# First attention layer: scores computed in both orientations, operands spread from SBUF to SBUF

## Chip, cores and metric

The kernel runs on one core of one Trainium2 chip. The metric is the device time of one launch, in microseconds, smaller being better; a kernel's figure is the median of three runs.

## What is computed

There are 32 sequences of 128 tokens with 128 features, and two layers. Each layer adds a cross attention on a context and then a feed-forward part, both after a layer norm:

```python
x = x + xattn0(layernorm(x), ctx, mask)      # 16 heads of 8
x = x + moe(layernorm(x))                    # 8 experts, the best 2 of each token
x = x + xattn1(layernorm(x), ctx, mask2)     # 16 heads of 64
x = x + ffn(layernorm(x))                    # 128 -> 512 -> 128
# xattn0, for one sequence and head:
scores = q @ k.T / sqrt(8)                   # 128 queries x 128 keys, masked keys at -1e8
out = softmax(scores) @ v                    # the heads side by side, then @ Wo.T + bo
```

## The kernel before

The engines run fixed programs that are ordered by hand and tied by semaphores. There are four stretches: the first attention with the routing (some 340 us), keys of the second layer computed ahead (13 us), the experts' tiles (135 us), and the second layer (450 us). The change concerns the first.

In the first stretch every engine has a function `step0(n, p)` that is unrolled at both ends and looped in between by `over_steps`, for n from -3 to 35. A step holds pieces of several sequences, so that the work of one hides the delays of another: scores of n, transposes of n - 1, weighted values and output of n - 2, routing of n - 3 and n - 4, projections of n + 2. Each engine takes its pieces strictly in the order written, and the order differs from engine to engine.

Queries and keys are split into a high and a low part, so that a product in the fast 32-bit format (fp32r) keeps precision. A head has 8 features and 4 pairs of parts, hence 32 rows. DVE forms the parts (L909 to L918, L864), ACT one of them (L687). The parts reach their rows through DRAM: SP writes the keys' parts (L448) and the queries' (L456) to a scratch tensor, and one step later reads the keys back into the diagonal blocks of `KBD` (L442, four transfers) and the queries into `QS` (L444). A unit g of 4 heads is then one matmul with 512 columns (L1138), after a bf16 matmul that writes the mask into the bank (L1135). Queries are on the partitions, so DVE takes the row maximum along the free axis (`row_max`, L840), ACT the exponentials with their sums, one head at a time (L641, an ACTIVATE and an ACTIVATION_READ_ACCUMULATOR each), PE transposes 16 blocks of 128x128 (`transpose_unit`, L1120), and DVE (L851) and ACT (L655) copy two banks each to SBUF. PE multiplies by the values (L1145, 16 matmuls on column halves). The reciprocal sums go through POOL (`RB`, L551), a transpose (L1230) and ACT (`RTS`), and DVE applies them (L943); PE projects out (L1176), DVE adds to `X` (L876), and norm and routing follow. POOL does the norm's power (L294, L297), keeps the rows (L562) and issues two indirect scatters for each sequence (L566). The second layer's values are projected beside this, 2 matmuls of 512 columns (L1213, L1245), and stored to DRAM by SP (L452).

After the last step PE transposes the contexts for the keys ahead (L1259).

Of the kernel before, what the change touches and what calls it, by code (L numbers as in the profile page):

```python
# [14 lines left out]
NB = 32  # L31
# [3 lines left out]
NU = NH // G  # L35
DH0 = P // NH
# [12 lines left out]
FILL0 = 1e8  # L49
FILL1 = 1e6  # L50


def bf16_parts(value):

    import numpy as np
    parts, rest = [], np.float32(value)
    for _ in range(3):
        bits = np.array([rest], np.float32).view(np.uint32)
        part = ((bits + 0x7FFF + ((bits >> 16) & 1)) & 0xFFFF0000).astype(np.uint32).view(np.float32)[0]
        parts.append(float(part))  # L60
        rest = np.float32(rest - part)
    return parts
# [20 lines left out]

def exists(m):

    return not isinstance(m, int) or 0 <= m < NB


def loads(m, p):

    return 8 * (m - p) + 16


def is_sequence(k, m):

    return isinstance(m, int) and m == k
# [19 lines left out]
def build(nc, x, ctx_in, mask_keys, mask_queries, wq0, bq0, wk0, bk0, wv0, bv0, wo0, bo0,  # L116
          gate_w, moe_w1, moe_w2, wq1, wkv1, wout1, bout1, ffn_w1, ffn_b1, ffn_w2, ffn_b2, out, c_dram, xs, ys):
    ctx = ExitStack()
    with ctx:
# [6 lines left out]
        v_dram = nc.dram_tensor("second_layer_values", (NB, P, INNER), FP32, kind="Internal").ap()  # L126
        ctx.enter_context(nc.allow_non_contiguous_dma(reason="small bias and weight layouts"))
        bank = [ctx.enter_context(nc.psum_tensor(f"bank{i}", [P, 512], FP32)) for i in range(8)]
        S_BANK, T_BANK = bank[0:2], bank[2:4]
        Y_BANK = (bank[4], bank[5], bank[6], bank[4])  # L130
        M_BANK, M2_BANK = bank[7], bank[5]
        O_BANK = bank[4][:, 3 * P:4 * P]
        FILL_BANK = bank[6]
# [3 lines left out]
        ones3 = sb("ones3", [P, P], BF16)  # L137
        one1 = sb("one1", [1, 1])
# [14 lines left out]
        patt = sb("patt", [1, P])  # L153
        pcol = sb("pcol", [P, 1])
        brow_f = sb("brow_f", [1, 2, 3, P])
        brow_b = sb("brow_b", [1, 2, 3, P], BF16)
        brow = sb("brow", [P, 2, P], BF16)
        out_bias = sb("out_bias", [P, 2, P])
        mk_bc = sb("mk_bc", [P, NB * P], U8)
        mk3 = sb("mk3", [P, NB * P], U8)  # L160
        mk_rows = sb("mk_rows", [P, NB * P], BF16)
# [5 lines left out]
        VZ = YT[:, :, 0:PAIRS, :].rearrange("p a k (m w) -> p a (k m) w", w=DH1)  # L167
# [7 lines left out]
        w1 = sb("w1", [P, NE, HC * P])  # L175
        w2 = sb("w2", [P, NE, HC, P])
# [13 lines left out]
        QC, KC, PARTS = QF[:, 0, 0, :], QF[:, 1, 0, :], HF[:, 0, :, :]  # L190
# [6 lines left out]
        RTS = sb("RTS", [P, P])  # L197
        RB = sb("RB", [P, P])
# [4 lines left out]
        PTC = w1[:, 0:NU, :]  # L203
# [78 lines left out]
        def norm_dve_stats(dve, s, prev_x, m, p):  # L282

            if prev_x is not None:
                wait(dve, prev_x, m + 1)
# [1204 lines left out]
```

## Time and profile before

| | us |
|---|---|
| median of 3 runs (lowest 944.79, highest 948.67) | 947.89 |
| the profiled execution | 945.56 |
| its span, first to last instruction | 943.9 |
| PE busy over the span | 892.3 |
| ACT, DVE, POOL busy | 692.6, 670.9, 446.2 |

Engines: PE is the matrix engine (PEld its weight loads), DVE the vector engine, ACT the scalar engine, POOL GpSimd, and SP issues most DMAs (SPq). In a timeline a row has the start, the time until the last of its instructions ended, engine, line of the code, operation, and output<-input by the program's names, with partitions x elements. Instructions of one engine overlap: what an instruction costs its engine is read from its start to the next one's start, and the printed duration is an upper bound. "[0.15 <-X]" is idle time ahead of the row and what ended it.

### The profile page before, as it was taken

Reading aid. Unit: us, or ns where it says so; the run is one execution under the profiler, and the core shown is the slowest. Engines: PE = TensorE matmul, PEld = TensorE weight load, DVE = VectorE, ACT = ScalarE, POOL = GpSimd, SP = SyncE. Lnnn points to the kernel's source line nnn. Section 1 sums busy time; section 2 is a strip of 40 time slices with the busy share of each in tenths; the row PEclk is TensorE's granted clock in tenths of the full one; section 3 lists DMA queues with packets and bytes.
Section 4 is the critical chain, followed back from the end, with each engine's and each line's share of the span. In section 5 each row is a group of like instructions: output and inputs, shape, how many; then the busy total and the mean of one; then the engine's idle time right before and its main releaser. Section 6 shows DMA issues by size and latency. Waiting matters only on the chain. (4 is left out here: it accounts for less than half of the span.)

```text
span 943.9 us, 30049 instructions
## 1 busy us (share of the span) xinstructions
PE 892.3 (95%) x8399; PEld 788.4 (84%) x8399; DVE 670.9 (71%) x2149; ACT 692.6 (73%) x2690; POOL 446.2 (47%) x739
## 2 busy tenths in 40 slices
PE   3899999999999979999996899999999999999996
PEld 2577777777777769999996799999999999999995
DVE  5689999989898862222225788887778778777873
ACT  1799999999998933333335999978878887887782
POOL 4024444444443461111116777766666666666542
PEclk9899999999999979999998999999999999999998
DMA  3776667766667421222221122212111211211110
GB/s 117 226 213 217 208 222 223 221 208 224 218 213 229 138 72 61 69 72 67 67 101 23 58 63 64 71 44 68 61 55 51 67 61 39 67 61 63 37 52 9
DMA packets 113590, 103.87 MB, mean 110 GB/s; under 512 B 11793, under 2 KB 100659, under 8 KB 113526
## 3 DMA queue, kind: packets, MB, share of 16 engines
q1 hardware_dynamic: 106626, 88.81, 29.9%
q0 software_dynamic: 6112, 13.90, 4.8%
q8 instruction: 29, 0.48, 0.2%
q10 hardware_dynamic: 788, 0.39, 0.2%
q14 instruction: 35, 0.29, 0.1%
HBM read 56.53 MB, written 46.53 MB: 109 GB/s over the span
## 5 line engine op out<-in xcount | busy, mean ns | idle before, releaser
L641 ACT ACTIVATE PR<-PR,nmx 128x128 f32<-128x128 f32 x512 | 198.1, 390 | 4.9 <-DVE nmx L840 2.5
L641 ACT ACTIVATE PR<-bank,nmx 128x128 f32<-128x128 f32 x512 | 182.1, 384 | 8.1 <-issue 7.6
L334 POOL TENSOR_TENSOR PR<-PR,rden 128x512 f32<-128x512 f32 x128 | 133.6, 1044 | 94.4 <-DVE rden L845 94.3
L1120 PE MATMUL bank<-ident,PR 128*128 128x128 f32 x1024 | 156.4, 276 | 3.9 <-POOL PR L334 1.5
L1120 PEld LDWEIGHTS bank<-ident,PR 128*128 128x128 f32 x1024 | 118.8, 141 | 47.5 <-issue 36.6
L641 ACT ACTIVATION_READ_ACCUMULATOR PR<-bank,nmx 128x1 f32 x512 | 114.5, 224 | 0.0
L1330 PE MATMUL bank<-XCT,wqk 128*128 128x128 f32 x864 | 109.7, 281 | 0.4 <-ACT XCT L629 0.4
L732 ACT ACTIVATE H<-bank 128x512 f32<-128x512 f32 x70 | 41.8, 597 | 90.5 <-PE bank L1305 90.5
L1330 PEld LDWEIGHTS bank<-XCT,wqk 128*128 128x128 f32 x864 | 102.4, 195 | 3.4 <-ACT XCT L629 0.6
L840 DVE TENSOR_REDUCE nmx<-bank 128x4 f32<-128x512 f32 x128 | 86.6, 677 | 15.0 <-PE bank L1138 14.3
L641 ACT ACTIVATION_READ_ACCUMULATOR PR<-PR,nmx 128x1 f32 x512 | 96.8, 189 | 0.0
L840 DVE TENSOR_REDUCE nmx<-PR 128x4 f32<-128x512 f32 x128 | 85.8, 671 | 3.9 <-ACT PR L648 3.9
L648 ACT ACTIVATE PR<-bank,fill_q 128x512 f32<-128x512 f32 x128 | 85.2, 676 | 1.7 <-PE bank L1345 1.7
L1003 DVE COPY YT<-bank 128x512 f32<-128x512 f32 x108 | 72.7, 681 | 19.1 <-PE bank L1330 19.1
L599 POOL DMA_INDIRECT QF<-expert_outputs,gidx x64 | 65.4, 1022 | 35.8 <-POOL gidx L596 25.3
L294 POOL TENSOR_SCALAR veps<-mv 128x1 f32<-128x1 f32 x128 | 28.4, 222 | 110.2 <-DVE mv L310 98.2
L297 POOL TENSOR_TENSOR rstd<-veps,expo 128x1 f32<-128x1 f32 x128 | 73.0, 570 | 14.5 <-POOL veps L294 7.8
L581 POOL DMA_DIRECT2D expert_outputs<-PR x35 | 19.0, 542 | 120.4 <-DVE PR L994 120.4
L1138 PE MATMUL bank<-KBD,QS 128*128 128x512 f32 x128 | 75.6, 590 | 0.0
L566 POOL DMA_INDIRECT expert_inputs<-wide,scat_idx x64 | 65.9, 1030 | 16.9 <-issue 10.1
L1305 PE MATMUL bank<-PR,w 128*128 128x128 f32 x560 | 68.4, 276 | 0.5 <-DVE PR L986 0.5
L1312 PE MATMUL bank<-w,H 128*128 128x128 f32 x560 | 68.3, 275 | 0.0
(192 smaller groups left out, 2083.5 us busy)
## 6 DMA issues: line engine op xcount, KB each, us to landing
second_layer_values<-wide SPq DMA_DIRECT2D x32, 512.0 KB, 3.2
wide<-second_layer_values SPq DMA_DIRECT2D x32, 512.0 KB, 3.3
expert_outputs<-HF SPq DMA_DIRECT2D x32, 256.0 KB
expert_outputs<-HF SPq DMA_DIRECT2D x64, 128.0 KB, 1.9
KBD<-expert_outputs SPq DMA_DIRECT2D x128, 64.0 KB
QS<-expert_outputs SPq DMA_DIRECT2D x32, 256.0 KB
PR<-expert_inputs SPq DMA_DIRECT2D x36, 128.0 KB, 2.1
expert_outputs<-PR POOLq DMA_DIRECT2D x35, 128.0 KB, 2.0
```

Source lines behind the costliest of these rows:

```text
L297: nc.gpsimd.tensor_tensor(rstd[:, p, :], veps[:, p, :], expo[:], ALU.pow).then_inc(s["rstd"], 1)
L334: nc.gpsimd.tensor_tensor(unit, unit, rden[:, p, G * g:G * g + G].unsqueeze(2).broadcast_to([P, G, P]), ALU.mult).then_inc(s["nm"], 1)
L566: nc.gpsimd.indirect_dma_start(xs, bass.IndirectOffsetOnAxis(scat_idx[:, p, k:k + 1], 0), XK[:, p, :], None).then_inc(rt[f"sc{p}"], 16)
L641: last = nc.scalar.activation(PR[:, g, j * P:(j + 1) * P], scored, ACT.Exp, bias=nmx[:, p, h:h + 1], accum_out=den[:, p, h:h + 1])
L648: nc.scalar.activation(PR[:, g, :], S_BANK[g % 2][:], ACT.Identity, bias=fill_q[:, bass.ds(m, 1)]).then_inc(c["sh"], 1)
L840: nc.vector.tensor_reduce(nmx[:, p, G * g:G * g + G], scored.rearrange("p (j k) -> p j k", j=G), AXX, ALU.max, negate=True).then_inc(s["mx ...
L1003: nc.vector.tensor_copy(YT[:, p, G * g:G * g + G, :].rearrange("p h s -> p (h s)"), Y_BANK[g][:]).then_inc(c["yc"], 3 if g == 2 and early( ...
L1120: last = nc.tensor.transpose(T_BANK[g % 2][:, j * P:(j + 1) * P], PR[:, g, j * P:(j + 1) * P], ident[:])
L1138: mm(S_BANK[g % 2][:], QS[:, p, g, :], KBD[:, p, g, :, :].rearrange("p j s -> p (j s)"), start=False, stop=True, skip_group_check=True).th ...
L1305: last = mm(bank[k][:, i * P:(i + 1) * P], w1[:, e, i * P:(i + 1) * P], XT[:, k, :], start=True, stop=True)
L1312: last = mm(bank[4 + k][:, 0:P], H[:, k, i, :], w2[:, e, i, :], start=(i == 0), stop=(i == HC - 1))
L1330: last = mm(Y_BANK[g][:, j * P:(j + 1) * P], wqk1[:, 1 - g // 2, chunk * P:(chunk + 1) * P], XCT[:, p, 1 - g // 2, :], start=True, stop=True)
```

## The change

It rewrites the first stretch and its ends.

- Heads go in 6 units of 3 (the last has 1). The parts lie in `PARTS`, 4 rows of 1 KB on a partition (a key and a query row in each), and six DMAs, `spread_parts`, put each on its own partition of `KQ`, from SBUF to SBUF. Three more DMAs (`read_blocks`) copy the keys into the diagonal blocks of `KBD`; one reads the mask from DRAM into row 96 (`read_mask`), which replaces the mask's matmul.
- `scores0` gives scores with queries on the partitions; DVE takes only their maximum from them (`row_max0`). PE transposes the negated maxima (`turn_tops`), ACT and DVE split them in two parts (`top_high`, `top_low`), and two DMAs (`move_tops`) put these into rows 96 and 97 of `QBD`, the diagonal blocks of queries, which ACT fills (`query_blocks`, three copies on 32 partitions).
- `turned_scores` computes the scores again with keys on the partitions and the maximum subtracted, from `KS` (a dense copy of the keys by POOL, `dense_keys`) and `QBD`. ACT's exponentials (`exponentials0`, 6 instead of 16, without accumulators) give what the 16 transposes and 4 copies gave. The sums come from columns of ones in the values; they are transposed with the output (`turn_sums`, 2 transposes), DVE normalises, and PE transposes back (`turn_normalised`).
- POOL takes over the keys' parts (`key_high`, `key_low`) and adds the output bias (`add_bias`), which had been two small matmuls.
- The pipeline is deeper: n runs from -5 to 38. Scores of m start in step m and end in m + 1, turned scores and values come in step m + 2 (values as PE's last item of the step), output in m + 4, routing ends in m + 7.
- Half of the experts' weights load after the first layer (8 DMAs of 256 KB, waited for at expert 4); the first two values and gather indices of the second layer are fetched during the experts.

PE's order in a step: output n - 4; scores n - 1 units 2, 3; key and query projection n + 1; sums turned n - 3; rows turned; unit 4; turned scores n - 2 units 0, 1; half of the second layer's values; unit 5; counts; turned unit 2; normalised rows turned n - 3; turned 3; other half; maxima turned n - 1; turned 4; logits; turned 5; first-layer value projection and scores n units 0, 1; inputs n + 2 transposed; weighted values n - 2. DVE's: norm of n - 6; maximum 1 of n - 1; routing; output added n - 4; maxima 2, 3; masked keys n + 1; sums; normalise n - 3; query low part; maximum 4; places; copy of the turned rows; maximum 5; next rows; `top_low` n - 1; logits and slots; norm of n + 4; maximum 0 of n. POOL's: key parts n + 1; power; bias; variances, power; dense keys n; rows kept; two scatters. SP's: values stored n; context n + 3; mask n; blocks n; spread n + 1; maxima moved n - 1; weights.

The core of the diff:

```diff
-            KBD = first_layer.enter_context(nc.sbuf_tensor("KBD", [P, 2, NU, G, P], FP32R))
-            QS = first_layer.enter_context(nc.sbuf_tensor("QS", [P, 2, NU, P], FP32R))
+            KBD = first_layer.enter_context(nc.sbuf_tensor("KBD", [P, 2, NH, P], FP32R))
+            KQ = first_layer.enter_context(nc.sbuf_tensor("KQ", [P, 2, NG, 2, P], FP32R))
+            KS = first_layer.enter_context(nc.sbuf_tensor("KS", [P, 2, NG, P], FP32R))
+            PARTS = first_layer.enter_context(nc.sbuf_tensor("PARTS", [P, 2, 4, 2, P], FP32R))
+            QBD = first_layer.enter_context(nc.sbuf_tensor("QBD", [P, 2, NH, P], FP32R))
...
-                    wait_apart(sp, (a["kw"], 16 * (n + 2)), (a["s"], NU * (n)))
-                    for j in range(G):
-                        rows = spread(q, 1).rearrange("(g j x) s -> j x g s", g=NU, j=G)[j]
-                        sp.dma_start(KBD[32 * j:32 * j + 32, q, :, j, :].bitcast(FP32), rows).then_inc(a["bd"], 16)
-                    wait_apart(sp, (a["qw"], 32 * (n + 2)), (a["s"], NU * (n)))
-                    sp.dma_start(QS[:, q, :, :].bitcast(FP32),
-                                 spread(q, 0).rearrange("(g x) s -> x g s", g=NU)).then_inc(a["qs"], 16)
...
+                for g in range(NG):
+                    count = heads_of(g)
+                    sp.dma_start(KQ[0:32 * count, p, g, :, :].bitcast(FP32),
+                                 PARTS[DH0 * HG * g:DH0 * (HG * g + count), p, :, :, :].bitcast(FP32)).then_inc(a["sp"], 16)
...
+                for j in range(HG):
+                    count = NG if j == 0 else NG - 1
+                    sp.dma_start(KBD[32 * j:32 * j + 32, p, j::HG, :].bitcast(FP32),
+                                 KQ[32 * j:32 * j + 32, p, 0:count, 0, :].bitcast(FP32)).then_inc(a["bd"], 16)
...
+                sp.dma_start(KBD[96:97, p, :, :].bitcast(FP32),
+                             mask_dram[bass.ds(m, 1), :].unsqueeze(1).broadcast_to([1, NH, P])).then_inc(a["mw"], 16)
...
+                for i in range(2):
+                    sp.dma_start(QBD[96 + i:97 + i, p, :, :].bitcast(FP32), TOP[:, i, :].bitcast(FP32)).then_inc(a["tw"], 16)
...
+            def key_high(m, p):
+                wait_apart(pool, (a["kc"], m + 1), (a["sp"], 16 * NG * (m - 1)))
+                nc.gpsimd.tensor_copy(PARTS[:, p, 0::2, 0, :], KC.unsqueeze(1).broadcast_to([P, 2, P])).then_inc(a["kh"], 1)
...
+                wait_apart(pool, (a["kh"], m + 1))
+                nc.gpsimd.tensor_tensor(PARTS[:, p, 1::2, 0, :], KC.unsqueeze(1).broadcast_to([P, 2, P]),
+                                        PARTS[:, p, 0::2, 0, :].bitcast(FP32), ALU.subtract).then_inc(a["kl"], 1)
...
+                nc.gpsimd.tensor_copy(KS[:, p, :, :], KQ[:, p, :, 0, :]).then_inc(a["ks"], 1)
...
+                nc.scalar.activation(PARTS[:, p, 0:2, 1, :], KQ_BANK[:, P:2 * P].unsqueeze(1).broadcast_to([P, 2, P]),
+                                     ACT.Identity, bias=bqk[:, 0:1]).then_inc(a["qh"], 1)
...
+                rows, count = slice(32 * j, 32 * j + 32), NG if j == 0 else NG - 1
+                nc.scalar.activation(QBD[rows, p, j::HG, :], KQ[rows, p, 0:count, 1, :], ACT.Copy).then_inc(a["qb"], 1)
...
+                count = heads_of(g)
+                nc.scalar.activation(PT[p][:, HG * g:HG * g + count, :],
+                                     ST_BANK[g % 2][:, 0:count * P].rearrange("p (j s) -> p j s", j=count), ACT.Exp,
+                                     bias=fill_k[:, bass.ds(m, 1)]).then_inc(a["e"], 1)
...
+            def query_low(m, p):
+                dve.wait_ge(a["qh"], m + 1)
+                wait(dve, a["sp"], 16 * NG * (m - 1))
+                nc.vector.scalar_tensor_tensor(PARTS[:, p, 2:4, 1, :], KQ_BANK[:, P:2 * P].unsqueeze(1).broadcast_to([P, 2, P]),
+                                               bqk[:, 0:1], PARTS[:, p, 0:2, 1, :].bitcast(FP32),
+                                               ALU.add, ALU.subtract).then_inc(a["ql"], 1)
...
+            def top_low(m):
+                dve.wait_ge(a["th"], m + 1)
+                wait(dve, a["tw"], 32 * m)
+                nc.vector.tensor_tensor(TOP[:, 1, :], TOP_BANK, TOP[:, 0, :].bitcast(FP32), ALU.subtract).then_inc(a["tl"], 1)
...
+                    wait_apart(pe, (a["bd"], 48 * (m + 1)), (a["mw"], 16 * (m + 1)))
+                wait(pe, a["mx"], NG * m + g - 1)
+                count = heads_of(g)
+                mm(S_BANK[g % 2][:, 0:count * P], KQ[0:97, p, g, 1, :],
+                   KBD[0:97, p, HG * g:HG * g + count, :].rearrange("p j s -> p (j s)"),
+                   start=True, stop=True).then_inc(a["s"], 1)
...
+            def turn_tops(m, p):
+                pe.wait_ge(a["mx"], NG * (m + 1))
+                nc.tensor.transpose(TOP_BANK, nmx[:, p, :], ident[:]).then_inc(a["top"], 1)
...
+                wait(pe, a["e"], NG * m + g - 1)
+                count = heads_of(g)
+                mm(ST_BANK[g % 2][:, 0:count * P], KS[0:98, p, g, :],
+                   QBD[0:98, p, HG * g:HG * g + count, :].rearrange("p j s -> p (j s)"),
+                   start=True, stop=True).then_inc(a["st"], 1)
```

## Rows read from the trace of the kernel before

**Rows 1.** The page's second part: busy tenths in 40 slices of 23.6 us.

```profile
PE   3899999999999979999996899999999999999996
DVE  5689999989898862222225788887778778777873
```

**Rows 2.** Stretches: span, busy PE, PEld, DVE, ACT, POOL, granted clock, DMA.

```profile
212.00:236.00 24.00, 23.84 (x211) 18.33 (x209) 22.04 (x87) 21.91 (x101) 10.87 (x20) 1.00 0.69 224
519.00:543.00 24.00, 20.87 (x233) 19.00 (x234) 18.87 (x47) 23.42 (x86) 17.85 (x25) 1.00 0.18 57
```

**Rows 3.** PE's value matmuls of sequences 0, 28 and 31, and the first matmul behind the steps.

```profile
41.37 1.97 PE L1145 MATMUL bank<-YT 128*64 128x128 f32 x32
...
309.08 1.97 PE L1145 MATMUL bank<-YT 128*64 128x128 f32 x32
...
330.90 1.97 PE L1145 MATMUL bank<-YT 128*64 128x128 f32 x32
...
341.20 0.31 PE L1254 MATMUL bank<-ident,mq_f 32*128 32x32 f32 x1
```

**Rows 4.** PE's timeline inside one step.

```profile
200.70 0.38 PE L1135 MATMUL bank<-mk_rows,ones 128*128 x1
...
201.15 1.02 PE L1245 MATMUL bank<-wv,XCT 128*128 128x512 f32 x2
202.01 0.60 PE L1120 MATMUL bank<-ident,PR 128*128 128x128 f32 x4
202.44 0.38 PE L1135 MATMUL bank<-mk_rows,ones 128*128 x1
...
203.06 1.97 PE L1145 MATMUL bank<-YT 128*64 128x128 f32 x32
204.96 0.66 PE L1120 MATMUL bank<-ident,PR 128*128 128x128 f32 x4
```

**Rows 5.** DVE's timeline over the same step, from one norm to the next.

```profile
200.12 0.28 DVE L308 BATCH_NORM_STATS2 stats<-X 128x6 f32 x1
...
200.89 0.17 DVE L897 TENSOR_REDUCE slot_f<-picked 128x16 f32 x1 [0.15 <-DVE picked L894]
...
204.40 0.69 DVE L840 TENSOR_REDUCE nmx<-bank 128x4 f32<-128x512 f32 x1
205.01 0.68 DVE L851 COPY YT<-bank 128x512 f32<-128x512 f32 x1
205.61 0.34 DVE L302 TENSOR_SCALAR XN<-X,mv,rstd 128x128 f32 x1
205.86 0.28 DVE L943 TENSOR_TENSOR OT<-bank,RTS 128x128 f32<-128x128 f32 x1
...
209.70 0.28 DVE L308 BATCH_NORM_STATS2 stats<-X 128x6 f32 x1
```

**Rows 6.** ACT's timeline: two copies of 512 columns.

```profile
202.03 0.65 ACT L655 ACTIVATE YT<-bank 128x512 f32<-128x512 f32 x1
202.51 0.66 ACT L662 ACTIVATE wide<-bank 128x512 f32<-128x512 f32 x1
```

**Rows 7.** POOL: the page's group of the second layer; a scatter.

```profile
L334 POOL TENSOR_TENSOR PR<-PR,rden 128x512 f32<-128x512 f32 x128 | 133.6, 1044 | 94.4 <-DVE rden L845 94.3
...
203.20 1.10 POOL L566 DMA_INDIRECT expert_inputs<-wide,scat_idx  x1 [0.20 <-POOL wide L562]
```

**Rows 8.** SP's issues, and the page's DMA table (us to landing last).

```profile
208.81 1.78 SPq L442 DMA_DIRECT2D KBD<-expert_outputs  x4
...
second_layer_values<-wide SPq DMA_DIRECT2D x32, 512.0 KB, 3.2
...
expert_outputs<-HF SPq DMA_DIRECT2D x64, 128.0 KB, 1.9
```

**Rows 9.** POOL and DVE at one moment of the second layer.

```profile
513.12 1.03 POOL L334 TENSOR_TENSOR PR<-PR,rden 128x512 f32<-128x512 f32 x1
...
513.17 1.07 DVE L302 TENSOR_SCALAR XN<-X,mv,rstd 128x128 f32<-128x128 f32 x1 [0.26 <-POOL rstd L297]
```

More of the change, by code:

```diff
@@ L49 @@
 FILL0 = 1e8
+MASK_ROW = 1e4
 FILL1 = 1e6
[L53 to L62, printed above, removed]
+AHEAD0, BEHIND0 = 5, 7
+LOOP0 = 2 * ((BEHIND0 + 2) // 2)
+KQ0, KC0, VAL0 = -1, -1, 2
+FIRST0, LAST0 = -AHEAD0, NB - 1 + BEHIND0
 def over_steps(engine, step, first, last, ahead, behind=2, between=None, every=3):
@@ L563, in step0 @@
[L563 to L571 removed]
+            over_steps(pool, step0, FIRST0, LAST0, AHEAD0, BEHIND0 + 1)
@@ L688, in step0 @@
[L688 to L696 removed]
+                    query_blocks(n, p, 0)
@@ new lines, in normalise @@
+            def normalise(m, p):
+                dve.wait_ge(a["rd"], m + 1)
+                wait(dve, a["tt"], m)
+                for t in range(2):
+                    first = OUT_BANK[:, DH1 * t:DH1 * t + 1]
+                    rows = bass.AP(first.tensor, first.offset, [first.ap[0], [P + 32, 2], [DH0, G], [1, DH0]])
+                    last = nc.vector.tensor_tensor(
+                        ON[:, DH1 * t:DH1 * t + DH1].rearrange("p (r j d) -> p r j d", r=2, j=G), rows,
+                        rden[:, p, PAIRS * t:PAIRS * t + PAIRS].rearrange("p (r j) -> p r j", r=2).unsqueeze(3)
+                        .broadcast_to([P, 2, G, DH0]), ALU.mult)
+                last.then_inc(a["on"], 1)
@@ new lines, in step0 @@
+                if exists(n - 3):
+                    read_turned(n - 3, q)
+                if exists(n - 7):
+                    picked_places(n - 7)
+                if exists(n - 1):
+                    row_max0(n - 1, q, 5)
+                if exists(n - 7):
+                    next_rows(n - 7)
+                if exists(n - 1):
+                    top_low(n - 1)
+                if exists(n - 6):
+                    read_logits(n - 6)
+                if exists(n - 7):
+                    slots(n - 7)
@@ new lines, in values0, with turn_sums @@
+            def values0(m, p):
+                pe.wait_ge(a["e"], NG * (m + 1))
+                pe.wait_ge(a["vc"], m + 1)
+                for h in range(NH):
+                    k, t = h // 2, h % 2
+                    last = mm(OV_BANK[DH1 * t:DH1 * t + DH1, P * (k // G):P * (k // G) + P], VZ[:, p, h, :], PT[p][:, h, :],
+                              start=(k % G == 0), stop=(k % G == G - 1))
+                last.then_inc(a["pv"], 1)
+            def turn_sums(m):
+                pe.wait_ge(a["ou"], m + 1)
+                for r in range(2):
+                    last = nc.tensor.transpose(OUT_BANK[:, r * P:(r + 1) * P], OU[:, r, :], ident[:])
+                last.then_inc(a["ut"], 1)
@@ new lines, in step0 @@
+                if exists(n + 1):
+                    project_v1(n + 1, q, 0)
+                if exists(n - 1):
+                    scores0(n - 1, q, 5)
+                if exists(n - 7):
+                    wait(pe, rt["xct"], upto(n - 6))
+                    if isinstance(n, int):
+                        wait(pe, a["ou"], upto(n - 3))
+                        wait(pe, rt["lgc"], upto(n - 7))
+                        wait(pe, rt["next"], upto(n - 8))
+                    counts(n - 7)
+                if exists(n - 2):
+                    turned_scores(n - 2, p, 2)
```

993 lines of the change are left out of this document (570 added, 423 removed).

## Prediction

> **What bounds the kernel now.** I read the page's slices first [rows 1]. Over the first 13 slices, some 300 us, PE stands at nine tenths or more nearly throughout, and DVE at eight or nine: two engines are close to full, so neither alone can be blamed. The table by stretches sharpens this [rows 2]: in its first line, 24 us in the middle of the first layer, PE is busy 23.84, DVE 22.04, ACT 21.91, POOL only 10.87, at the granted clock 1.00; its second line has 1.00 also where PE is busy 20.87 of 24, so I cost no change of the clock. Next I look for the length of a step. The value matmuls of sequence 0 start at 41.37 and those of sequence 28 at 309.08 [rows 3]: 28 steps of 9.56 us. The last three take 21.8 together, and 10.3 more pass from the last values to the first matmul behind the steps.
>
> Inside a step [rows 4] PE runs from matmul to matmul. The reader should see that no row there waits for a DMA, though every operand goes through DRAM: the trip is hidden by the pipeline. So **leaving DRAM out gains nothing by itself**; what counts is how much work each engine has in a step. DVE [rows 5] needs 9.58 from one norm (200.12) to the same norm of the next sequence (209.70), with almost no wait for others, but with waits for its own results like the 0.15 at 200.89. PE and DVE are thus both at the step's length, and a step becomes shorter only if both get less to do.
>
> The sum is made against the profiled execution: 945.6 us, of which 943.9 are the span. The median lies 2.3 above it, inside the spread of the three runs, and I make no correction.
>
> **PE, part by part.** Four transposes take 0.43 (202.01 to 202.44), 0.11 each; a mask's and a score's matmul together 0.45 (200.70 to 201.15), 0.44 us for each 1000 columns [rows 4]. Removed are 17 transposes (16 of the probabilities, one of the sums), 1.83; four mask matmuls of 512 columns, 0.90; two small bias matmuls, 0.11. Added are the turned scores, again 2048 columns, 0.90; four transposes (two of the sums, one normalised, one of the maxima), 0.43; and 12 starts in place of 8, for which I take 0.1. Net -1.41, a step of 8.15. That leaves the small holes as they are, for instance 0.17 between the end of the pair that began at 202.44 (202.89) and the values at 203.06. With four such holes gone PE's step would be 7.5. Nothing is added to the values (1.90, 203.06 to 204.96) or to the second layer's projections (0.86 each, 201.15 to 202.01).
>
> **DVE, part by part** [rows 5]. A maximum over 512 columns takes 0.61 (204.40 to 205.01), a bank's copy 0.60 (205.01 to 205.61), an operation on 128 columns 0.25 (205.61 to 205.86). Removed: four maxima 2.44, two copies 1.20, and five operations on 128 columns (both key parts, the scaled queries, their low part, the product with the sums) 1.25. Of 9.58 remain 4.69: the norms, the masked keys, the reciprocal, the routing. Added: the maxima over the same 2048 columns in six pieces, 2.44 + 2 x 0.06 = 2.56; the queries' low part on 256 columns, 0.4; the normalising in two pieces, 0.4; `read_turned` and `top_low`, 0.25 each. Sum 3.86, a step of 8.55. In the new order other work stands between most results and their use; I take five waits of 0.15 away: 7.8.
>
> Then a **new wait**. `top_low` needs the last maximum's way over PE (`turn_tops`) and ACT (`top_high`), and only `next_rows` stands between the two on DVE. The way has a transpose (0.3), ACT's copy and the hand-overs; ACT's 512 columns take 0.48 [rows 6], so a copy of 128 with its hand-overs lies between 0.2 and 0.5. I take 0.6 for the stall beyond `next_rows`. Behind it on DVE are queued the logits, slots and the next step's maximum 0, and behind these PE's values, which share a bank with the logits. DVE's step: 7.8 + 0.6 = **8.4 us**, more than PE's 8.15. Bounds: 7.8 if the stall vanishes, 9.15 if it stays and the own waits stay too.
>
> **What lies beside this.** ACT: exponentials and block copies on 2048 columns each, the second layer's values 1024, three pieces of 256 and two of 128, in all 6144 columns, 12 times 0.48 = 5.8 [rows 6]; 16 exponentials with their accumulators go. It is hidden as long as the step is longer than some 6.3. POOL had 10.87 in 24 us, 4.3 a step [rows 2]. A two-input operation on 512 columns takes it 1.04 [rows 7]: the key parts (512 columns) 1.04, the dense keys (768) at most 1.56, the bias 0.3, less a copy of 0.3: 6.9, and 7.9 with the holes around its two scatters (1.10 each). Hidden under 8.4, but only just. SP: issues cost 0.445 (four in 1.78) [rows 8]; six spreads, three blocks, two maxima, mask, context, values and a weight are 15, or 6.7; before it was 11. In eight steps two or three more come, 8.0, still below 8.4.
>
> **The DMA path.** Projection of n + 1 early in step n, scores near the end of step n + 1: PE's order gives it a step and about 4 us. It holds ACT's and DVE's pieces (0.4 each), POOL's two (1.1), six issues (2.7), a landing, three issues (1.3), a landing: 5.9 and two landings. The shortest landing in the table is 1.9 for 128 KB, the longest 3.2 for the 512 KB of values [rows 8]: 9.7 to 12.3 against 12.4. No trace of before shows a spread inside SBUF; I take 2.2, near the smaller transfer, so this path waits for nobody.
>
> **The ends.** The routing of the last sequence ends five steps after its values instead of two. Tail steps are set by POOL's two scatters and chains of small operations; three more cost between 0 and 8, I take +4. The first steps have 9 issues instead of 8 on the same path, -3 to +3, taken at 0. The indices and values fetched ahead shorten the second layer's start by -2 (0 to -2). Half the experts' weights load while keys are projected ahead and the first four experts run; that covers 2 MB, and costs only if expert 4 waits.
>
> **Sum.** 28 x (8.4 - 9.56) = -32.5; the last three steps at 0; ends +2: 945.6 - 30.5 = **915 us**.
>
> **Rivals.**
> *PE sets the step.* If DVE's stall fills with work and the holes on PE close, the step is 7.5: 945.6 - 57.7 + 2 = 890. For it: PE's own sum. Against: DVE's sum without any stall is already 7.8.
>
> *POOL and DVE block each other.* At 513.12 POOL runs 1.03 and DVE's norm, started at 513.17, takes 1.07 instead of the 0.34 it takes elsewhere, ending just behind POOL [rows 5, 9]. In the first layer POOL was busy under half the time; now it would be 6.9 of 8.4, beside two such norms and a few small copies. Two waits of some 0.35 bring 9.1: 945.6 - 12.9 + 2 = 935. The Trainium skill, SBUF — State Buffer, Who interferes with whom, has a rule that speaks against this change: DVE's fast modes and GpSimd hold one port pair exclusively, so the later one stands still. The row agrees, with its 0.73 more. By that rule all five of DVE's copies and scalar operations of a step could wait; at 0.35 each the step would be 10.15 and the time 964, an estimate.
>
> *No change.* Both the own waits of 9.15 and one such block: a step of 9.5, 946.
>
> *The DMA path takes the place.* The values' 512 KB are issued ahead of the blocks on one queue, and the spread's packets lie behind each other. If the landings take 4.0 each, the path is 13.9, and the step 13.9 - 4 = 9.95: 945.6 + 10.9 + 2 = 958. It decides against the change from 3.8 each. For it: the 3.2 of the values. Against: neither transfer is as large in one issue.
>
> **How the numbers follow.** A measurement can tell 0.5% from no change. Forecast (900 to 927) 0.50; PE's 890, 0.14; blocking, 935, 0.18; no change 0.07; slower, 0.11. Faster by over 0.5% hold the first three, 0.82. The range leaves out most of the slower case and a little at the lower end: 888 (7.5 a step, no tail) to 945 (9.15 and a tail of 8).
>
> **What would show it.** Right: values some 8.4 apart, DVE's idle time before `top_low` released by ACT at about 0.6, PE's holes larger, ACT and SP with slack, no idle of PE released by a DMA. Wrong: PE waiting on `KBD` (the DMA path), or norms on DVE near 1 us beside `dense_keys` (blocking), or gaps of PE near zero (PE's rival). The forecast falls if POOL's wide copies cost far more than two-input operations, or if the tail exceeds 8.

## Result and profile after

| | before | after |
|---|---|---|
| median, us | 947.61 | 1052.09 |
| lowest and highest | 944.79, 948.9 | 1047.95, 1055.59 |
| span of the profiled execution | 943.9 | 1047.9 |
| PE busy | 892.3 | 919.6 |
| DVE, ACT, POOL busy | 670.9, 692.6, 446.2 | 626.1, 662.5, 510.8 |

The changed kernel takes 1.111 times as long, 95% interval 1.109 to 1.113. DVE and ACT have less to do than before, and yet the kernel is 104 us slower. The page's slices (busy tenths of PE, granted clock) show where: PE is no longer full in the first 16 slices [rows 1].

```profile
PE   3787878888778778599999969999999999999996
...
PEclk9589888888888998589999989999999999999998
```

PE's timeline: value matmuls of sequences 0 and 31, and the first matmul behind the steps.

```profile
57.09 2.74 PE L1447 MATMUL bank<-PR,YT 128*64 128x128 f32 x32
...
421.73 3.68 PE L1447 MATMUL bank<-YT 128*64 128x128 f32 x32 [0.72 <-ACT YT L788]
...
444.82 0.31 PE L1594 MATMUL bank<-ident,mq_f 32*128 32x32 f32 x1
```

With [rows 3] this divides the loss:

| stretch | before | after | more |
|---|---|---|---|
| up to the values of sequence 0 | 41.37 | 57.09 | 15.7 |
| 31 steps, values 0 to 31 | 289.53 (9.34 each) | 364.64 (11.76 each) | 75.1 |
| values 31 to the next stage | 10.30 | 23.09 | 12.8 |
| all the rest | 602.7 | 603.1 | 0.4 |

So a step of 11.76 is the main loss. What is full in it? The stretches of 50 us (columns as in [rows 2]) have no full engine, and the granted clock is 0.79, between its two levels (1.2 and 2.4 GHz), so a part of the matmuls ran at 1.2 GHz:

```profile
200.00:250.00 50.00, 40.25 (x234) 28.75 (x236) 26.39 (x122) 28.39 (x60) 23.06 (x43) 0.79 0.55 151
```

But SP's queue, which isn't counted as busy anywhere on the page, has no hole. Its own waits between 100 and 300 (us in total, times, longest) were 51.6 us before, some 2.5 in each of 21 steps, and are 0.5 now; the first two rows here are of before, the last two of the changed kernel:

```profile
SPq L113 <- DVE HF L864: 42.0, 19, 2.5
SPq L113 <- DMA KBD<-expert_outputs: 7.1, 12, 0.9
...
SPq L91 <- PE bank L1420: 0.3, 1, 0.3
SPq L91 <- POOL PARTS L610: 0.2, 1, 0.2
```

One step in a loop, from one pair of maxima to the next:

```profile
198.66 1.23 SPq L488 DMA_DIRECT2D QBD<-TOP  x2
200.13 0.41 SPq L434 DMA_DIRECT2D w_low<-in_L_ffn_w_dram  x1
200.88 0.37 SPq L493 DMA_DIRECT2D second_layer_values<-wide  x1
201.45 0.35 SPq L328 DMA_DIRECT2D CX<-in_ctx_dram  x1
202.28 0.58 SPq L479 DMA_DIRECT2D KBD<-key_mask_rows  x1
203.14 2.00 SPq L468 DMA_DIRECT2D KBD<-KQ  x3
205.47 4.97 SPq L458 DMA_DIRECT2D KQ<-PARTS  x6
210.56 1.22 SPq L488 DMA_DIRECT2D QBD<-TOP  x2
```

The 15 issues take 9.9, the gaps between them 2.0, together the 11.9 from 198.66 to 210.56; in the gaps the trace has register and semaphore instructions of SP, not waits. A spread costs 0.83, a block 0.67, a maximum's row 0.61, the mask's row from DRAM 0.58; only the other three that touch DRAM cost the 0.35 to 0.45 that I had taken for all of them [rows 8]. In the unrolled steps, where the gaps are smaller, 14 issues and 0.8 of gaps make 10.65 (332.19 to 342.84).

How the others come to wait for SP is seen at 215: the values are stored late, ACT's copy waits for that store, PE for the copy, and the maxima, which PE turns behind it, come late to SP, which by then is busy with the next spreads.

```profile
215.00 0.37 SPq L493 DMA_DIRECT2D second_layer_values<-wide  x1
219.55 4.97 SPq L458 DMA_DIRECT2D KQ<-PARTS  x6
220.03 0.60 ACT L747 ACTIVATE wide<-bank 128x512 f32<-128x512 f32 x1 [4.82 <-DMA second_layer_values<-wide]
...
220.68 2.07 PE L1410 MATMUL bank<-wv,XCT 128*128 128x512 f32 x2 [4.97 <-ACT wide L747]
...
222.54 0.42 PE L1427 MATMUL bank<-ident,nmx 128*16 128x128 f32 x1
223.09 0.27 ACT L780 ACTIVATE TOP<-bank 16x128 fp32r<-16x128 f32 x1 [1.52 <-PE bank L1427]
223.48 0.28 DVE L1028 TENSOR_TENSOR TOP<-bank,TOP 16x128 fp32r<-16x128 f32 x1 [7.21 <-ACT TOP L780]
...
224.73 1.23 SPq L488 DMA_DIRECT2D QBD<-TOP  x2
```

This picture allows two readings: SP's time sets the step (theory A), or a ring through the single buffer of the values does, and SP is only drawn into it (theory E). Besides these, the transfers themselves could be slow (theory B), or the new order's handovers (theory C). The experiments take them apart.

### The profile page after: what moved, and what is told of

It reads as the page before. It is cut to its first block and busy times, and to the rows that moved or that the text cites. A ratio compares the mean times of both kernels' runs of the same rounds, so it can differ in the third digit from the quotient of the medians.

```text
span 1047.9 us, 29342 instructions
## 1 busy us (share of the span) xinstructions
PE 919.6 (88%) x8049; PEld 796.8 (76%) x8049; DVE 626.1 (60%) x2156; ACT 662.5 (63%) x1922; POOL 510.8 (49%) x829
## 5 line engine op out<-in xcount | busy, mean ns | idle before, releaser
L1410 PE MATMUL bank<-wv,XCT 128*128 128x512 f32 x128 | 85.6, 757 | 43.7 <-ACT wide L747 43.4
L1437 PE MATMUL bank<-QBD,KS 98*128 98x384 f32 x192 | 73.9, 436 | 28.3 <-DMA QBD<-TOP 24.4
L1005 DVE TENSOR_REDUCE nmx<-bank 128x3 f32<-128x384 f32 x192 | 94.2, 504 | 2.9 <-PE bank L1420 2.8
L1420 PE MATMUL bank<-KBD,KQ 97*128 97x384 f32 x192 | 83.5, 487 | 7.3 <-DVE nmx L1005 3.5
L1387 PE MATMUL bank<-ident,PR 128*128 128x128 f32 x512 | 77.3, 274 | 2.6 <-POOL PR L348 1.5
L1437 PEld LDWEIGHTS bank<-QBD,KS 98*128 98x128 f32 x192 | 39.0, 219 | 52.7 <-issue 38.7
L618 POOL CAST KS<-KQ 128x768 fp32r<-128x768 f32 x32 | 26.4, 824 | 100.0 <-DMA KQ<-PARTS 58.7
L774 ACT ACTIVATE QBD<-KQ 32x640 fp32r<-32x640 f32 (+1 forms) x96 | 73.5, 765 | 1.6
L747 ACT ACTIVATE wide<-bank 128x512 f32<-128x512 f32 x64 | 38.1, 596 | 50.5 <-DMA second_layer_values<-wide 41.7
```

What stands on the lines that cost most here:

```text
L774: nc.scalar.activation(QBD[rows, p, j::HG, :], KQ[rows, p, 0:count, 1, :], ACT.Copy).then_inc(a["qb"], 1)
L1005: nc.vector.tensor_reduce(nmx[:, p, HG * g:HG * g + count], S_BANK[g % 2][:, 0:count * P].rearrange("p (j k) -> p j k", j=count), AXX, ALU ...
L1387: last = nc.tensor.transpose(T_BANK[g % 2][:, j * P:(j + 1) * P], PR[:, g, j * P:(j + 1) * P], ident[:])
L1410: mm(V1_BANK[:], XCT[:, p, 1, :], wv1[:, 512 * half:512 * half + 512], start=True, stop=True).then_inc(a["pj"], 1)
L1420: mm(S_BANK[g % 2][:, 0:count * P], KQ[0:97, p, g, 1, :], KBD[0:97, p, HG * g:HG * g + count, :].rearrange("p j s -> p (j s)"), start=True ...
L1437: mm(ST_BANK[g % 2][:, 0:count * P], KS[0:98, p, g, :], QBD[0:98, p, HG * g:HG * g + count, :].rearrange("p j s -> p (j s)"), start=True, ...
```

## Experiments

**What one issue costs.** Behind the last store, groups of four issues of one form, the whole kernel in front unchanged (`US` 128 x 4 KB, `UD` 128 x 4 x 1 KB in SBUF):

```diff
+ price(*[(UD[:, i, :], unit_dram[0:P, 256 * i:256 * i + 256]) for i in range(4)])
+ price(*[(UD[:, i, :], US[:, 256 * i:256 * i + 256]) for i in range(4)])
+ price(*[(UD[0:96, i, :], US[24 * i:24 * i + 24, :]) for i in range(4)])
+ price(*[(UD[0:P, i, :], US[32 * i:32 * i + 32, :]) for i in range(4)])
...
```

> The changed kernel with groups of four DMA issues of one shape each behind the last store, with nothing else running: the price of an issue by itself (start to start in a group). Theory A1 (SBUF as source is what costs): DRAM to SBUF 0.37 to 0.45, every SBUF to SBUF form 0.6 or more whatever its partitions. Theory A2 (the shape costs: 24 partitions into 96 can't be dealt evenly to 16 queues): SBUF to SBUF with 128 to 128 or 96 to 96 costs as a DRAM read, 24 to 96 costs 0.83 also when DRAM is source or target. The span grows by some 40 us through the groups themselves.

SP's queue there, one issue of each form: DRAM to 128 partitions (1055.15), 128 to 128 (1059.07), 24 to 96 (1067.53), 32 to 128 (1073.05), 8 to 32 (1081.45), 32 to 32 with 512 B (1086.00), DRAM to 96 (1089.94), 24 to DRAM (1093.21).

```profile
1055.15 0.43 SPq L579 DMA_DIRECT2D UD<-unit_rows  x1
1059.07 0.59 SPq L579 DMA_DIRECT2D UD<-US  x1
1067.53 0.82 SPq L579 DMA_DIRECT2D UD<-US  x1
1073.05 0.60 SPq L579 DMA_DIRECT2D UD<-US  x1
1081.45 0.71 SPq L579 DMA_DIRECT2D UD<-US  x1
1086.00 0.59 SPq L579 DMA_DIRECT2D UD<-US  x1
1089.94 0.43 SPq L579 DMA_DIRECT2D UD<-unit_rows  x1
1093.21 0.37 SPq L579 DMA_DIRECT2D unit_rows<-US  x1
```

Neither theory holds as a whole. SBUF to SBUF costs 0.17 more than a DRAM read of the same form (0.60 against 0.43), as A1 has it and A2 does not; but a store of 24 partitions from SBUF to DRAM cost 0.37, so it is SBUF at both ends that costs, not SBUF as source. And 24 partitions into 96 cost another 0.2, as A2 has it; 24 into 96 with DRAM at one end was not tried (the read was 96 rows into 96, the store 24 into 24). It isn't the spreading as such: 32 into 128 costs 0.60, 8 into 32 0.71. The price is that of the issue alone: nothing else ran, and the next issue started 0.04 to 0.06 behind the end of the one before.

**Fewer issues.** Units 3 to 5 are not spread:

```diff
-                for g in range(NG):
+                for g in range(3):
```

> The changed kernel without the spreads of units 3 to 5: their heads compute with zeros, so routing and the number of expert tiles differ and only the first stretch is to be compared. Theory A (SP's issue time): three issues less are 2.5 us less in each step; issue to issue of the maxima's move in the unrolled steps falls from 10.7 to some 8.2 to 8.6, in the loops from 12 to 13.5 to some 9.5 to 11. Theory B (landings): the packets are halved, a landing of some 3 falls by 1 at most, so at most 1 us a step.

The heads of units 3 to 5 compute with zeros. From one pair of maxima to the next, the unrolled steps behind the loops fall from between 10.0 and 11.3 to between 8.3 and 9.3, those in the loops from between 11.4 and 14.2 to between 9.2 and 11.7, one at a loop's edge aside. SP's queue:

```profile
88.53 1.23 SPq L488 DMA_DIRECT2D QBD<-TOP  x2
...
94.59 2.57 SPq L458 DMA_DIRECT2D KQ<-PARTS  x3
97.28 1.23 SPq L488 DMA_DIRECT2D QBD<-TOP  x2
```

The spreads take 2.4 less, and the mean of the unrolled steps behind the loops falls by 2.0, from 10.8 to 8.8, somewhat under A's 2.5 and twice the 1 that B allows; 8.8 is also about what the engines themselves need (`one_spread`, below).

**More issues, in the kernel before.** Behind the values' store, three or six copies of the spread's form into a buffer that nobody reads:

```diff
+                    for i in range(6):
+                        sp.dma_start(UD[:, i, :], US[:]).then_inc(unit, 16)
```

> The kernel before, with three more issues on SP in each step behind the values' store: copies of 24 partitions with 4 KB into 96 with 1 KB, the spread's form, into a buffer that nobody reads. Theory A (SP's issue time has to fit in the step): SP's issues of a step take 4.8 us and the gaps around them some 1.5; with 2.5 more that is 8.8 to 9.0, still below the 9.56 of PE and DVE: no change, 945 to 955 us. Theory B (what these transfers do to the others' landings): 0.29 MB more on 2.1 MB a step, and half of the loss that six such copies bring.

> The same with six such issues. Theory A: 4.8 + 1.5 + 5.0 = 11.3 to 11.5 us of SP in a step, so SP sets it: 28 x 1.8 to 2.0 = 50 to 56 us more, 995 to 1010 us, though not one instruction of PE, DVE, ACT or POOL is added. Theory B: twice the loss of three copies, whatever that was; if transfers don't matter, under 10 us.

Six: 1037.39 (1.0935, 1.090 to 1.097); three: 968.90 (1.021, 1.017 to 1.025). No instruction of PE, DVE, ACT or POOL was added. With six, SP runs without a hole (0.3 us of waits between 100 and 300), 11.7 from one group to the next, and PE, full before [rows 2], falls to 42.33 of 50:

```profile
207.77 5.01 SPq L460 DMA_DIRECT2D UD<-US  x6
...
219.48 5.04 SPq L460 DMA_DIRECT2D UD<-US  x6
```

This reproduces most of the loss in the old kernel without touching its engines. The copies also move 0.59 MB a step, but the DMA engines' share between 200 and 250 went only from 0.69 to 0.74, and SP has no waits to speak of, so it is its issues that fill the step. My numbers were too low in both: with three I expected no change, but the copies took 0.92 each there, 2.8 in place of 2.5, which is more than the 2.5 of slack that SP had before. Its waits fell to 1.5 us between 100 and 300, the step was 9.90 in the mean, and PE waited 12.6 us for `QS`.

**Issues moved to ACT.** First the values' store and the context's load, then the mask's read too:

```diff
+                    wait_apart(act, (a["pjv"], 2 * (n + 2)))
+                    act.dma_start(v_dram[n + 1], V_OUT).then_inc(a["vst"], 16)
...
+                    load_ctx(act, a, n + 4, p)
```

and for the second

```diff
                     query_blocks(n - 1, q, 2)
+                if exists(n):
+                    read_mask(n, p)
```

> The changed kernel, with two issues of each step (the values' store and the context's load, 0.37 and 0.36 us, with gaps of some 0.2 each) issued by ACT instead of SP; transfers, waits and order of the data stay. Theory A (SP's issue time): 0.95 to 1.2 us less in each of some 31 steps, so 1015 to 1023 us. Theory B (landings and transfers): nothing changes in bytes or path, 1045 to 1057 us.

> light_on_act with the mask's read (0.58 us and its gap) on ACT as well, so that SP keeps the spreads, the blocks, the maxima and the weights. Theory A (SP's time sets the step): 0.7 to 0.85 less a step than light_on_act in some 31 steps, 1010 to 1016 us. Theory D (in light_on_act SP already waits for the others at the maxima, since ACT now does the issuing inside its own chain): under 10 us less, 1027 us or more.

1037.63 (1.092 to 1.101) and 1031.47 (1.086 to 1.091): 14 and 21 us gained, where A gave 29 to 37 and 36 to 42; the second lies in D's range. SP still has hardly any slack in the first (4.0 us of waits between 100 and 300) and some in the second (12.4), and PE now waits for ACT's copy of the first-layer values (8.7 and 10.5): a part of what SP gives up comes back on ACT. It shows without disguise where SP has room: with one spread of six (`range(1)`), and the same two issues on ACT,

> The changed kernel with one spread of six, and the values' store and context's load issued by ACT: SP has 5.5 us of issues in an unrolled step, some 7 in a loop, and the DMA engines less to move than before. The heads of the other units compute with zeros, so routing and the number of expert tiles differ and only the first stretch is to be compared. It shows the step that the other engines allow when SP is out of the way. My forecast for them: DVE 8.4 with its wait at the low part of the maxima, so the maxima's moves 8.2 to 8.7 apart. Theory C (the handovers between PE, ACT and DVE within the new order cost more than I took: in dram_early_light PE needed 9.35 from 215.47 to 224.82 for a step with no stall on a DMA): 9.2 to 9.7 apart, and the change could not have gained anything even with a free SP.

the unrolled steps are mostly 9.4 to 9.9, against 8.6 to 8.9 with one spread and nothing on ACT (`one_spread`, below). ACT's copy of the first-layer values comes late, and PE's projection of keys waits for it:

```profile
213.70 0.49 PE L1394 MATMUL bank<-XCT,wqkT 128*128 128x128 f32 x2 [0.91 <-ACT YT L760]
```

**Back through DRAM.** One write of `PARTS`, two reads into `KQ`, three into `KBD` from DRAM; the turned scores stay:

```diff
-                for g in range(NG):
-                    count = heads_of(g)
-                    sp.dma_start(KQ[0:32 * count, p, g, :, :].bitcast(FP32),
-                                 PARTS[DH0 * HG * g:DH0 * (HG * g + count), p, :, :, :].bitcast(FP32)).then_inc(a["sp"], 16)
+                sp.dma_start(parts_dram[p, 0:4 * P, :].rearrange("(x r) s -> x (r s)", r=4),
+                             PARTS[:, p, :, :, :].rearrange("p r k s -> p (r k s)").bitcast(FP32)).then_inc(a["pw"], 16)
...
+                sp.dma_start(KQ[0:96, p, 0:NG - 1, :, :].bitcast(FP32), rows[:, 0:NG - 1]).then_inc(a["sp"], 16)
+                sp.dma_start(KQ[0:32, p, NG - 1, :, :].bitcast(FP32), rows[0:32, NG - 1]).then_inc(a["sp"], 16)
```

> The changed kernel, with the parts going through DRAM again: one write of the whole PARTS buffer and two reads into KQ in place of the six spreads; the three block reads come from DRAM too. The turned scores and everything else stay. Theory A (SP's issue time sets the step): SP's six spreads (4.97 us) give way to three DRAM issues (some 1.2), and its three block reads fall from 2.0 to some 1.35, so a step of SP falls from 10.7 to 13.6 us to some 6 to 9 and the next bound appears, by my forecast 8.4 us a step: 915 to 940 us. Theory B (landings and transfers set the step, SP is only busy beside it): one landing of 2 to 3 us is added to the path, so the time stays at 1050 or rises. Theory C (the second pass of scores itself is too dear, on PE or DVE): the time stays above 1000, with SP idle.

992.45 (1.040 to 1.055): 60 us of the 104 come back, though every operand again takes one more landing. B falls. But the forecast of 915 to 940 falls too. In the changed kernel PE waited 12.7 us between 100 and 300 for the maxima's rows and not once for the blocks; here it waits for the blocks (us in total, times, longest), and a block's landing, 2.1 in the changed kernel, is 3.9 here (page's DMA table):

```profile
PE bank L1422 <- DMA KBD<-key_query_parts: 19.1, 10, 2.5
...
KBD<-key_query_parts SPq DMA_DIRECT2D x64, 80.0 KB, 3.9
```

Three orders of the issues on this route followed. With the reads at the end of the step:

```diff
-                if exists(n):
-                    read_mask(n, p)
-                    read_blocks(n, p)
...
                     load_piece(n)
+                if exists(n + 1):
+                    read_mask(n + 1, q)
+                    read_blocks(n + 1, q)
```

> The route through DRAM (dram_route) with SP's order changed: the mask and the five reads of n + 1 are issued at the end of step n, behind the maxima and the weights, where the write of n + 1 has just landed, in place of the middle of step n + 1 behind the values and the context of that step. Theory A2 (in dram_route the reads are issued late because SP is in order, and PE then waits for KBD, 19 us between 100 and 300 us, and POOL for KQ, 18 us): PE's wait on KBD goes, and the step falls from some 10.1 to 8.6 to 9.3: 935 to 965 us. Theory B (the DMA engines, busy 0.73 to 0.81 in these stretches, are the bound): the waits only move, 980 us or more.

1104.29 (1.156 to 1.169), a clear miss. Between 100 and 300 SP waited 69.0 us for the low part of the maxima, at their move; the reads stand behind that wait, and behind the reads the values' store, for which ACT waited 45 us. PE waits for ACT's copy and turns the next maxima only then: this fits the ring of theory E, here with SP not full. (The expectation of `dram_store_first` says that the reads waited for their write. That is wrong: among SP's waits there is none for the write.) With that store and the context on ACT, by the edit of `light_on_act`:

> dram_reads_early with the values' store and the context's load issued by ACT (as in light_on_act). Theory A: SP then has some 5 to 6.5 us of issues and waits in a step and is not the bound; ACT's copy of the values no longer waits for a store that is queued behind SP's other work (4 us of ACT's idle time in dram_route, 22 in the changed kernel). Next is DVE with its wait at the maxima's low part, by my forecast 8.4 a step: 915 to 945 us, below the kernel before if the forecast of the other engines was right. Theory C (a step of the changed order has another bound above 9.5 that SP hid): 950 us or more.

983.08 (1.033 to 1.041), in C's range and not in A's. And with the store in front of the reads, all on SP:

```diff
                     move_tops(n - 1, q)
+                if exists(n + 1):
+                    store_values(n + 1)
+                    read_mask(n + 1, q)
+                    read_blocks(n + 1, q)
+                if exists(n + 4):
+                    load_ctx(sp, a, n + 4, p)
                 if not isinstance(n, int):
                     load_piece(n)
```

> The route through DRAM with all issues on SP, in the order write of n + 1, maxima of n - 1, values stored of n + 1, mask and reads of n + 1, context of n + 4, weights. In dram_reads_early the store came behind the reads, which waited for their write, and ACT waited for the store (45 us between 100 and 300). Theory A: the store is issued within 1 us of ACT's copy, the reads some 1 us earlier than in dram_early_light, nothing is issued by ACT; SP has 6.5 to 9 us in a step. Step 8.8 to 9.6: 935 to 965 us. Theory B (the DMA engines, busy 0.81 to 0.89 in dram_early_light, hold it): KBD still lands 4 us behind its issue and PE waits for it: 970 us or more.

971.29 (1.020 to 1.029), the best one, but in B's range and not in A's: 9.47 a step (48.32 to 341.80 for the values). The DMA engines are now the busiest part beside PE, 0.86 of the time:

```profile
200.00:250.00 50.00, 46.34 (x367) 33.69 (x367) 38.01 (x181) 40.01 (x86) 32.73 (x58) 1.00 0.86 246
```

**What the engines need when SP is out of the way.** One spread of six, nothing on ACT (the other units' heads compute with zeros):

```diff
-                for g in range(NG):
+                for g in range(1):
```

> The changed kernel with one spread of six and nothing moved to ACT: SP has some 6.5 us of issues in an unrolled step and 8 to 10 in the loops. Heads of the other units compute with zeros, so only the first stretch is to be compared. one_spread_light gave 9.8 a step with ACT issuing two DMAs in its own chain (PE waited 0.3 to 0.9 a step for ACT's value copies). Theory A with my forecast for the engines (8.4): unrolled steps 8.2 to 8.8 apart, where SP has 2 us to spare, so ACT's own issues were what held one_spread_light at 9.8. Theory C (the handovers of the new order hold the step above 9.2 whoever issues): 9.2 to 9.8 in the unrolled steps too.

The unrolled steps are 8.6 to 8.9 once the early loads are over, the loops mostly 8.7 to 10.5, the mean 9.36 (values at 50.25 and 340.41), and SP has 27 us of waits between 100 and 300. ACT still waited for stores, so the ring of theory E was tested with a second buffer for the values, in three kernels:

```diff
-        V_OUT = wide[:, PAIRS:2 * PAIRS, :].rearrange("p k s -> p (k s)")
+        V_OUT = wide[:, PAIRS:3 * PAIRS, :].rearrange("p (a k) s -> p a (k s)", a=2)
...
-                    wait_apart(act, (a["vst"], 16 * m))
+                    wait_apart(act, (a["vst"], 16 * (m - 1)))
```

> The changed kernel with two buffers for the second layer's values, so that ACT's copy for n + 1 waits for the store of n - 1 and no longer for that of n. Theory A (SP's issue time alone sets the step): SP's issues stay what they are, back to back, so the unrolled steps stay 10.7 to 11.0 apart and the time falls by 10 us at most, 1040 to 1055. Theory E (the ring through the values' store sets the step; SP is full only because it waits in order): the waits of PE for ACT's copy (20 us between 100 and 300) go and the time falls by their share, 31 x 1 = 30 us or more, 1020 or less.

1048.95 (1.099 to 1.108), against 1052.09: 3 us gained, in A's range, where E gave 30. PE waits 0.2 us for ACT's copy between 100 and 300, not 20.3, but other waits have taken that place (19.5 for the maxima's rows, 12.0 for the blocks), and SP is as full as in the changed kernel: no wait between 100 and 300, and 10.63 from 354.00 to 364.63.

```profile
354.00 1.21 SPq L488 DMA_DIRECT2D QBD<-TOP  x2
...
359.53 4.97 SPq L458 DMA_DIRECT2D KQ<-PARTS  x6
364.63 1.21 SPq L488 DMA_DIRECT2D QBD<-TOP  x2
```

So in the changed kernel the ring that the rows at 215 show is a consequence; SP's time is the cause. Where SP has room, the ring does cost:

> one_spread (one spread of six, the other units' heads compute with zeros, only the first stretch to be compared) with two buffers for the second layer's values. Theory E: the loops fall from 9.4 to 9.7 a step to the 8.7 of the unrolled steps or below, so that the values' matmuls of sequence 0 and 31 are some 270 us apart (290 in one_spread), 8.4 to 8.7 a step as forecast for the engines. Theory C: the loops stay at 9.3 or more, 285 us or more apart, held by the engines' own handovers.

The mean step falls from 9.36 to 9.04 (values at 48.32 and 328.46): 10 us over the 31 steps, half of what E said. Between the maxima's moves at 100.36 and 144.67 five steps take 8.86 each, with PE as good as full:

```profile
100.00:150.00 50.00, 49.20 (x387) 35.63 (x387) 41.00 (x192) 41.59 (x90) 33.82 (x59) 1.00 0.52 157
```

> dram_store_first with two buffers for the second layer's values. Theory E (the ring still costs there): the step falls from 9.4 to some 8.7 to 9.0, 31 x 0.4 to 0.7 = 12 to 22 us, 950 to 960 us. Theory B (DMA engines at 0.80 to 0.90): no change, 965 to 975 us.

972.03 (1.020 to 1.027): no change. In this order on the DRAM route the ring is not what holds the step. What does was not isolated: in `dram_store_first` PE waited 5.7 us between 100 and 300 for the blocks, with the DMA engines busy 0.80 to 0.90.

## Why the prediction was wrong

**The step that failed** is "SP: issues cost 0.445 each (four in 1.78)", from which I made 6.7 for the 15 issues of a step, "still below 8.4" with two or three more. The count of 15 was right; the time was 11.9. Of the 5.2 missing, the spreads are 2.3 (4.97 for 2.67), the blocks 0.7, the maxima 0.3, and the gaps between the groups, which I had left out altogether, 2.0; the four issues from and to DRAM came out as taken. I had carried the price of a DRAM read over to copies inside SBUF. The trace of before holds the row that spoke against it, three copies from SBUF to SBUF (one partition each) in its first 20 us, 0.65 each, next to DRAM reads of 0.40 to 0.43. No steady step of before has one, and I had looked only there:

```profile
16.11 1.95 SPq L464 DMA_DIRECT2D brow<-brow_b  x3
18.11 0.40 SPq L322 DMA_DIRECT2D CX<-in_ctx_dram  x1
18.56 0.42 SPq L380 DMA_DIRECT2D mk_bc<-in_mask_BxS_bf_dram  x1
```

At 0.65 for the eleven inner issues and 0.42 for four that is 8.8, and with seven gaps of 0.2, which SP's queue of before shows too, 10.2: above PE's and DVE's step, and the forecast would have been slower than before. SP's waits of before say the same more simply: with 2.5 us of slack in a step there was no room for four more issues of 0.65 and 0.2 more on each of seven others, together 4.

The Trainium skill, Perfetto Trace Analysis, DMA Instruction — HWDGE (DVE, Sync), says that the interval shown for an issue holds a wait for a lock, the making of the descriptors and the semaphore's push, with the transfer itself outside. The groups agree: the next issue starts 0.04 to 0.06 behind the one before, while the data of a group had landed only 1.2 to 2.0 behind its last issue (3.7 for stores of 512 KB). The skill's DMA: Bandwidth & Descriptors, Why a DMA increments its semaphore by 16 and not by 1, says that a copy is dealt to the largest number of DMA engines up to 16 that divides the outermost size of both sides, and that the issuing sequencer writes the missing increments itself. That would be 12 engines for 24 into 96 and 16 for 32 into 128, and agrees with 0.82 against 0.60; but 8 into 32, 8 engines by the same rule, cost 0.71, less than with 12, and the store of 24 partitions to DRAM, again 12, cost 0.37, so no run here shows that this is the reason.

**The ends** failed too. The fill I took at 0 (-3 to 3), and it was +15.7: from the second group of spreads at 29.90 on SP waits for nobody, and 7 remain where it has room (48.32 in `one_spread_two_buffers`). The tail I took at +4 (0 to 8), and it was +12.8, and 12 with SP free. The last sequences' routing follows one behind the other, 4.6 apart, through the kept rows, the norm and the scatters:

```profile
435.30 0.29 POOL L623 COPY wide<-XND 128x128 f32<-128x128 f32 x1 [0.50 <-DMA expert_inputs<-wide,scat_idx]
435.72 0.34 DVE L323 TENSOR_SCALAR XND<-X,mv,rstd 128x128 f32<-128x128 f32 x1 [1.29 <-POOL wide L623]
...
436.22 0.45 PE L1471 MATMUL bank<-ident,XND 128*128 128x128 f32 x1 [2.70 <-DVE XND L323]
...
439.89 0.29 POOL L623 COPY wide<-XND 128x128 f32<-128x128 f32 x1 [0.51 <-DMA expert_inputs<-wide,scat_idx]
```

No run changed the tail; this is read from the trace alone.

**What held, and by how much.** With SP out of the way the engines' step was 8.7 (unrolled) to 8.86, for a forecast of 8.4 inside bounds of 7.8 to 9.15. DVE was busy 7.3 of it (41.00 of 50), less than the 7.8 taken, but the wait at `top_low` is 1.3 instead of 0.6. PE was busy 8.7 (49.20 of 50), not 8.15: it is as good as full in this step, and PE's rival of 7.5 had no basis. PE's sum is the second one that was too low. I had 0.44 us for each 1000 columns of masks and scores alike, so that the turned scores cost what the masks gave back, and 0.1 more. Two turned units of 384 columns take 0.45 in `one_spread_two_buffers` (start to next start), 0.59 for each 1000:

```profile
122.44 0.61 PE L1437 MATMUL bank<-QBD,KS 98*128 98x384 f32 x2
122.89 1.02 PE L1410 MATMUL bank<-wv,XCT 128*128 128x512 f32 x2
```

Masks, scores and the second layer's values, which lie among each other on PE, took 3.71 a step before (start to start, 20 steps) and, with the turned scores, 5.00 here (5 steps): 1.3 more and not 0.1. PE's other rows fell by 0.5 more than I took. Why the smaller units cost more was not tested. ACT needs 7.4, not 5.8 to 6.3; POOL 6.0, below the 6.9 to 7.9.

So the forecast would have failed with a free SP too: at best 31 x (8.7 - 9.34) = -20, and +7 and +12 at the ends, about the time of before. That is an estimate from these rows; `one_spread_two_buffers` itself, with 9.04 a step, reaches the first matmul behind the steps at 350.81, 9.6 later than the kernel before [rows 3], and no version here beats that kernel.

**The rivals.** The locks of POOL and DVE did not come: the norms take 0.35 and 0.37 on average between 100 and 300 in the changed kernel, 0.34 before. The DMA path named the right side, slower, but for a reason that did not come, so this is luck: blocks land in 2.1 to 2.3, as I took it, and PE's wait is not for `KBD`; the transfers wait to be issued. (Its 9.95 was a slip for 9.9, 957 and not 958. The bounds 888 and 945 leave out the -2 of the values fetched ahead, and 945 holds the fill's 3 without saying so.) On the DRAM route the blocks did land late, 3.9 to 4.4, and PE waited for them (19.1 us in `dram_route`, 5.7 in `dram_store_first`). How busy the DMA engines were does not explain it: it was 3.9 too in `dram_reads_early`, where they were busy 0.53 to 0.60 between 100 and 300. Of the signs of being right, two failed that point at SP: PE waited for the maxima's rows, a DMA, and DVE waited 3.0 a step for `top_low`, not 0.6 (44.7 us in 15 steps between 100 and 300). The granted clock, which I had costed at nothing, fell to 0.79 to 0.90 between 100 and 300, where PE stood idle for up to 5 us at a time; with three spreads less it is 0.97 to 1.00. What the lower clock adds to the 104 us was not separated; SP's queue, without a hole, leaves it little room inside the steps.

## What to carry to other kernels

An engine that only issues DMAs can be the bound without any busy line showing it: add up its issues and the gaps between them for one step, each at the price of its own kind, and look for a row of that kind anywhere in the trace, the start-up included. Its own waits in a step are the slack that is left for more. A copy from SBUF to SBUF saves a landing but not an issue; where the landing was hidden anyway, splitting one transfer into six costs and brings nothing. A deeper pipeline is paid for at both ends, here 7 to 16 us in the fill and 12 to 13 in the tail, and that belongs into the sum with the length of the tail's chain.

## What was not expected of the hardware

- An issue from SBUF to SBUF takes SP 0.60, with 24 partitions into 96 0.78 to 0.82 (0.96 for the first of the group), with 8 into 32 0.68 to 0.73; a read from DRAM of 128 or 96 partitions 0.43.
- With issues on ACT too, SP's groups of six spreads took longer: 5.17 in the median in `light_on_act`, 4.97 in the changed kernel. Why is open: single spreads that overlapped an issue of ACT took 0.85 in the mean, the others 0.82, and in `three_light_on_act` it is 0.82 and 0.83.
- Of two issues that were moved to ACT, PE felt 13.9 us in 18 waits between 100 and 300 in `one_spread_light`, all for ACT's copy of the first-layer values; in `one_spread` that wait is not there.
